# Moving mixes, add issues, rhs rounding and late products to other places in a fused token-mixing, attention and int8 FFN kernel

**Trace summary.** The page is one execution under the profiler, slowest core; times in us unless marked ns, Lnnn a source line. Parts: engine busy times, 40 slices in busy tenths (PEclk is TensorE's granted clock), DMA queues, the critical chain, the costliest instruction groups (busy, mean ns, idle before and its releaser), DMA issues.

```text
span 97.5 us, 2095 instructions
## 1 busy us (share of the span) xinstructions
PE 89.4 (92%) x682; PEld 82.5 (85%) x682; DVE 79.8 (82%) x217; ACT 75.5 (77%) x151; POOL 60.6 (62%) x105
## 2 busy tenths in 40 slices
PE   5999979999999999299999999999999799999960
PEld 5988789999859998299999999999999469879940
DVE  4282997799599999992989599999999999899680
ACT  1407966999898979984899999786689999898520
POOL 3000035985273747964279999981866896999930
PEclk9999999999999999999999999999999999999999
DMA  2999996599899999999979899982000033010374
GB/s 51 292 311 347 275 244 256 135 319 303 171 200 192 193 240 232 208 235 326 227 188 303 165 215 240 236 159 57 8 30 3 3 108 114 0 36 0 108 231 157
DMA packets 8137, 17.35 MB, mean 178 GB/s; under 512 B 855, under 2 KB 4799, under 8 KB 8127
## 3 DMA queue, kind: packets, MB, share of 16 engines
q0 software_dynamic: 2880, 10.49, 47.5%
q1 hardware_dynamic: 4815, 6.47, 21.4%
q10 hardware_dynamic: 432, 0.27, 1.3%
HBM read 14.81 MB, written 2.41 MB: 177 GB/s over the span
## 4 chain that ended last, share of the span: by engine, by line
PE 57%; DVE 19%; DMA 9%; issue 5%; POOL 4%; ACT 2%; POOLq 0%; DVEq 0%; ACTq 0%
DMA x_low<-x_dram 9%; PE h_ps L923 8%; PE h_ps L927 7%; PE h_ps L925 7%; PE h_ps L907 7%; DVE convT L798 5%; PE h_ps L1018 5%; DVE stats L717 4%; PE uvg_ps L989 3%; PE h_ps L1014 3%; PE acc_ps L1074 2%; PE xt_ps L973 2%; PE uvg_ps L1067 2%; PE xt_ps L1074 2%; DVE amax L828 2%
## 5 line engine op out<-in xcount | busy, mean ns | idle before, releaser
L923 PE MATMUL h_ps<-w_high,x_high 128*128 128x256 f32 x112 | 33.7, 301 | 2.4 <-DMA x_low<-x_dram 1.8
L927 PE MATMUL h_ps<-w_high,x_low 128*128 128x256 f32 x112 | 31.3, 279 | 0.0
L925 PE MATMUL h_ps<-w_low,x_high 128*128 128x256 f32 x112 | 31.3, 279 | 0.0
L409 POOL TENSOR_TENSOR rstd<-mv,exponent 128x2 f32<-128x2 f32 (+2 forms) x21 | 18.6, 916 | 16.0 <-DVE mv L720 16.0
L923 PEld LDWEIGHTS h_ps<-w_high,x_high 128*128 128x128 f32 x112 | 21.1, 188 | 3.3 <-ACT x_sb L653 2.1
L925 PEld LDWEIGHTS h_ps<-w_low,x_high 128*128 128x128 f32 x112 | 21.1, 188 | 0.2
L927 PEld LDWEIGHTS h_ps<-w_high,x_low 128*128 128x128 f32 x112 | 21.1, 188 | 0.0
L717 DVE BATCH_NORM_STATS2 stats<-h_ps 128x6 f32<-128x256 f32 (+1 forms) x36 | 13.8, 419 | 3.6 <-PE h_ps L1027 2.9
L798 DVE SCALAR_TENSOR_TENSOR convT<-xnT,conv_minus,convT 128x255 f32<-128x255 f32 (+1 forms) x24 | 13.3, 605 | 0.1
L445 POOL DMA_DIRECT2D x_low<-x_dram x10 | 9.1, 935 | 5.4 <-ACT x_low L541 5.4
L541 ACT ACTIVATE x_low<-x_high 128x1024 fp32r<-128x1024 f32 x10 | 10.6, 1062 | 0.7 <-DMA x_high<-x_dram 0.6
(11 more groups left out here) (121 smaller groups left out, 189.6 us busy)
## 6 DMA issues: line engine op xcount, KB each, us to landing
x_high<-x_dram POOLq DMA_DIRECT2D x10, 512.0 KB, 5.6
x_low<-x_dram POOLq DMA_DIRECT2D x10, 512.0 KB, 7.8
x_sb<-x_dram SPq DMA_DIRECT2D x4, 512.0 KB, 9.2
out_dram<-fin SPq DMA_DIRECT2D x8, 256.0 KB
x_sb<-x_dram SPq DMA_DIRECT2D x3, 256.0 KB, 4.2
par_sb<-par_dram SPq DMA_DIRECT2D x1, 325.0 KB, 8.8
txt_sb<-txt_dram SPq DMA_DIRECT2D x1, 308.0 KB
out_dram<-fin SPq DMA_DIRECT2D x4, 77.0 KB
```

What stands on the lines that cost most here:

```text
L409: nc.gpsimd.tensor_tensor(out_ap, var_ap, exponent[0:out_ap.shape[0], 0:out_ap.shape[1]], ALU.pow).then_inc(done, 1)
L923: nc.tensor.matmul(h_of(g)[:, t, :], x_high[:, g % RING, kc, at], w_high[:, kc, :], start=(kc == 0 and t == 0), stop=False, skip_group_che ...
L925: nc.tensor.matmul(h_of(g)[:, t, :], x_high[:, g % RING, kc, at], w_low[:, kc, :], start=False, stop=False, skip_group_check=True)
L927: last = nc.tensor.matmul(h_of(g)[:, t, :], x_low[:, g % RING, kc, at], w_high[:, kc, :], start=False, stop=(kc == KC - 1), skip_group_che ...
```

**Timings so far.**

| | before |
|---|---|
| median of 3 runs | 98.95 us (98.14 to 99.02) |
| span of the profiled execution | 97.5 us |
| TensorE matmul busy | 89.4 us (92%) |
| VectorE busy | 79.8 us (82%) |
| ScalarE busy | 75.5 us (77%) |
| GpSimd busy | 60.6 us (62%) |
| granted TensorE clock, 40 slices | 9 tenths or more in all |

**Computes.**

```python
h = einsum('bhid,oi,od->bho', x, weighted_sum, weight)      # x: 4 x 512 x 256 x 4
h = concatenate([h, txt], axis=1)                           # 512 + 77 rows
n = layernorm(h)
gate = sigmoid(relu(n @ gate_w1 + b1) @ gate_w2 + b2)
glob = gate * (n @ U_w) * cumsum(n @ V_w, axis=1)
conv = xpad[:-2]*cw[:,0] + xpad[1:-1]*cw[:,1] + xpad[2:]*cw[:,2]   # xpad: n, padded
h = h + conv + glob @ out_w + out_b
n2 = layernorm(h)
# rows of n2 and columns of rhs rounded to int8 by their absmax, multiplied, scaled back
h = h + int8_matmul(n2, rhs)
```

**Modification.** It writes other places into the two tables. New waits stand beside them: copying the text rows into a PSUM bank, and the first token product of a group in a reused bank, also wait until the items there are centred; the first convolution tap waits for its parameters; the warming matmuls wait for the last gate. The places count to the highest one in the tables plus one, which is 1042 after the change, so place 1042 itself is not reached. `x_slot(g)`, `ring(g)` and `wait_ring` stand for index arithmetic that was written out; with these values they give the same slots and the same waits. The load loop for further whole groups and the extra wait in `rhs_fold` do not act here.

```diff
 GROUP_AT = dict(
-    stats=(2, 6, 13, 23, 31, 40, 50, 57),
-    rstd=(0, 4, 8, 15, 21, 32, 41, 44),
-    norm=(4, 12, 21, 34, 46, 58, 71, 76),
-    turn=(209, 353, 433, 577, 705, 833, 1009, 1017),
-    move=(6, 15, 27, 36, 49, 61, 73, 79),
-    hidden=(241, 371, 497, 625, 755, 865, 1014, 1020),
-    relu=(9, 19, 37, 42, 60, 66, 78, 83),
-    sums=(10, 15, 27, 32, 44, 49, 60, 64),
-    gates=(-1, 385, -1, 642, -1, 897, -1, 1023),
-    mid=(8, 17, 32, 38, 59, 67, 75, 84),
-    tap0=(8, 16, 26, 30, 46, 51),
+    stats=(2, 7, 13, 23, 30, 39, 50, 56),
+    rstd=(0, 4, 9, 16, 22, 33, 41, 45),
+    norm=(5, 14, 23, 36, 47, 60, 72, 76),
+    turn=(209, 338, 450, 593, 722, 867, 1009, 1016),
+    move=(7, 17, 27, 39, 51, 62, 74, 80),
+    hidden=(241, 385, 497, 625, 756, 882, 1014, 1021),
+    relu=(12, 20, 35, 41, 59, 65, 81, 83),
+    sums=(8, 15, 24, 31, 46, 49, 60, 64),
+    gates=(-1, 401, -1, 628, -1, 897, -1, 1022),
+    mid=(8, 18, 31, 40, 56, 69, 75, 82),
+    tap0=(10, 14, 27, 33, 43, 53),
...
-    chip_low1=(-1, 3, 7),
+    chip_low1=(-1, 3, 9),
     cast=(-1, -1, -1, 1, 3, 7, 14, 20),
-    negate0=(-1, -1, -1, 11, 20, 26, 43, 50),
-    add0=(-1, -1, -1, 5, 9, 13, 23, 30),
-    negate1=(-1, -1, -1, 14, 23, 35, 45, 56),
-    add1=(-1, -1, -1, 6, 11, 18, 24, 35),
+    negate0=(-1, -1, -1, 10, 15, 26, 43, 50),
+    add0=(-1, -1, -1, 5, 8, 12, 23, 31),
+    negate1=(-1, -1, -1, 11, 22, 33, 45, 55),
+    add1=(-1, -1, -1, 6, 11, 17, 25, 32),
...
 ITEM_AT = dict(
-    mix=(451, 465, 594, 722, 724, 818, 1012, 1016, 1024, 1027, 1030, 1035),
+    mix=(449, 451, 563, 723, 755, 866, 1012, 1018, 1020, 1026, 1029, 1036),
...
-    turn=(609, 641, 753, 898, 1010, 1018, 1025, 1029, 1032, 1036, 1039, 1042),
+    turn=(561, 626, 737, 881, 929, 1013, 1024, 1030, 1032, 1035, 1037, 1040),
...
-    product=(643, 754, 945, 1013, 1019, 1022, 1031, 1034, 1037, 1040, 1041, 1043),
+    product=(627, 753, 817, 1010, 1017, 1025, 1028, 1033, 1034, 1038, 1039, 1041),
...
-TXT_AT = dict(turn=337, hidden=354, gates=369, stats=4, uv=12, norm=10, move=13, relu=16, sigmoid=18, rstd=2)
-RHS_AT = dict(turn=370, low=0, round=11, out=14, fold=22, fold_low=55, high=0, fold_high=63)
+TXT_AT = dict(turn=305, hidden=337, gates=369, stats=4, uv=11, norm=9, move=13, relu=16, sigmoid=19, rstd=2)
+RHS_AT = dict(turn=417, low=0, round=6, out=21, fold=28, fold_low=52, high=0, fold_high=66)
-WARM_AT = {1038: 7}
+WARM_AT = {1042: 7}
...
             def put_txt(b):
-                act.wait_ge(h2_ready, j if b < B - 2 else j - 1 if b < B - 1 else LAST - 1)
+                read = j if b < B - 2 else j - 1 if b < B - 1 else LAST - 1
+                act.wait_ge(h2_ready, read)
+                act.wait_ge(xc_ready, read)
...
             def tok(g, kc):
                 if g >= 4 and kc == 0:
-                    pe.wait_ge(h2_ready, ITEMS_PER_B * b + (half + 1 if half < HALVES - 1 else half + 2))
+                    read = ITEMS_PER_B * b + (half + 1 if half < HALVES - 1 else half + 2)
+                    pe.wait_ge(h2_ready, read)
+                    pe.wait_ge(xc_ready, read)
...
                 if place in WARM_AT:
                     pe.wait_ge(xnT_ready, GROUPS)
+                    pe.wait_ge(gate_ready, B)
                     keep_warm(xt_ps[:, 0:P], WARM_AT[place])
```

More of the change, by code:

```diff
@@ L27 @@
 GROUP_AT = dict(
-    stats=(2, 6, 13, 23, 31, 40, 50, 57),
-    rstd=(0, 4, 8, 15, 21, 32, 41, 44),
-    norm=(4, 12, 21, 34, 46, 58, 71, 76),
-    turn=(209, 353, 433, 577, 705, 833, 1009, 1017),
-    move=(6, 15, 27, 36, 49, 61, 73, 79),
-    hidden=(241, 371, 497, 625, 755, 865, 1014, 1020),
-    relu=(9, 19, 37, 42, 60, 66, 78, 83),
-    sums=(10, 15, 27, 32, 44, 49, 60, 64),
-    gates=(-1, 385, -1, 642, -1, 897, -1, 1023),
-    sigmoid=(-1, 22, -1, 44, -1, 68, -1, 85),
-    gated=(-1, 10, -1, 22, -1, 40, -1, 52),
@@ L39 @@
-    high=(24, 25, 47, 48, 69, 72, 88, 89),
-    low=(18, 19, 36, 37, 54, 56, 67, 71),
-    mid=(8, 17, 32, 38, 59, 67, 75, 84),
-    tap0=(8, 16, 26, 30, 46, 51),
-    tap2=(9, 17, 28, 35, 47, 52),
-    chip_high0=(-1, 1, 5),
-    chip_high1=(-1, 2, 7),
+    stats=(2, 7, 13, 23, 30, 39, 50, 56),
[4 more added lines that the diff above has]
+    hidden=(241, 385, 497, 625, 756, 882, 1014, 1021),
@@ L46 @@
+    relu=(12, 20, 35, 41, 59, 65, 81, 83),
+    sums=(8, 15, 24, 31, 46, 49, 60, 64),
+    gates=(-1, 401, -1, 628, -1, 897, -1, 1022),
+    sigmoid=(-1, 21, -1, 44, -1, 67, -1, 85),
+    gated=(-1, 10, -1, 24, -1, 40, -1, 54),
+    high=(24, 25, 48, 49, 71, 73, 87, 88),
+    low=(17, 18, 35, 38, 54, 57, 67, 71),
+    mid=(8, 18, 31, 40, 56, 69, 75, 82),
+    tap0=(10, 14, 27, 33, 43, 53),
+    tap2=(12, 16, 29, 34, 44, 55),
+    chip_high0=(-1, 1, 4),
+    chip_high1=(-1, 2, 6),
     chip_low0=(-1, 1, 5),
-    chip_low1=(-1, 3, 7),
+    chip_low1=(-1, 3, 9),
@@ L48 @@
     cast=(-1, -1, -1, 1, 3, 7, 14, 20),
-    negate0=(-1, -1, -1, 11, 20, 26, 43, 50),
-    add0=(-1, -1, -1, 5, 9, 13, 23, 30),
-    negate1=(-1, -1, -1, 14, 23, 35, 45, 56),
-    add1=(-1, -1, -1, 6, 11, 18, 24, 35),
+    negate0=(-1, -1, -1, 10, 15, 26, 43, 50),
+    add0=(-1, -1, -1, 5, 8, 12, 23, 31),
+    negate1=(-1, -1, -1, 11, 22, 33, 45, 55),
+    add1=(-1, -1, -1, 6, 11, 17, 25, 32),
 )
 ITEM_AT = dict(
-    put=(-1, -1, 33, -1, -1, 57, -1, -1, 82, -1, -1, 94),
-    conv=(449, 450, 593, 721, 723, 817, 1011, 1015, 1021, 1026, 1028, 1033),
@@ L66 @@
-    turn=(609, 641, 753, 898, 1010, 1018, 1025, 1029, 1032, 1036, 1039, 1042),
-    ints=(41, 51, 64, 70, 74, 80, 87, 93, 95, 99, 102, 103),
-    product=(643, 754, 945, 1013, 1019, 1022, 1031, 1034, 1037, 1040, 1041, 1043),
-    out=(33, 41, 53, 59, 62, 68, 74, 76, 78, 80, 81, 82),
-    fin=(28, 33, 42, 47, 50, 55, 65, 67),
-)
-TXT_AT = dict(turn=337, hidden=354, gates=369, stats=4, uv=12, norm=10, move=13, relu=16, sigmoid=18, rstd=2)
-RHS_AT = dict(turn=370, low=0, round=11, out=14, fold=22, fold_low=55, high=0, fold_high=63)
+    put=(-1, -1, 34, -1, -1, 61, -1, -1, 79, -1, -1, 94),
@@ new lines @@
+    conv=(433, 434, 562, 721, 754, 865, 1011, 1015, 1019, 1023, 1027, 1031),
+    mix=(449, 451, 563, 723, 755, 866, 1012, 1018, 1020, 1026, 1029, 1036),
+    stats=(19, 20, 26, 37, 41, 47, 58, 62, 63, 69, 74, 78),
+    rstd=(13, 19, 28, 30, 34, 46, 48, 51, 52, 57, 67, 70),
+    centre=(29, 32, 37, 53, 57, 64, 78, 86, 89, 92, 96, 101),
+    keep=(28, 30, 42, 52, 58, 63, 77, 91, 95, 98, 100, 103),
+    scale=(22, 25, 32, 40, 45, 51, 61, 66, 70, 72, 75, 79),
+    round=(15, 18, 26, 35, 38, 44, 50, 56, 59, 61, 64, 68),
@@ new lines @@
+    lscale=(21, 29, 37, 42, 43, 47, 53, 60, 63, 66, 69, 71),
+    turn=(561, 626, 737, 881, 929, 1013, 1024, 1030, 1032, 1035, 1037, 1040),
+    ints=(38, 46, 54, 68, 70, 84, 90, 93, 97, 99, 102, 104),
+    product=(627, 753, 817, 1010, 1017, 1025, 1028, 1033, 1034, 1038, 1039, 1041),
+    out=(36, 42, 48, 59, 65, 68, 73, 76, 77, 80, 81, 82),
+    fin=(27, 36, 39, 49, 55, 58, 62, 65),
+)
+TXT_AT = dict(turn=305, hidden=337, gates=369, stats=4, uv=11, norm=9, move=13, relu=16, sigmoid=19, rstd=2)
@@ L75 @@
+RHS_AT = dict(turn=417, low=0, round=6, out=21, fold=28, fold_low=52, high=0, fold_high=66)
 DIAG_AT = 3
-WARM_AT = {1038: 7}
+WARM_AT = {1042: 7}
 FIN_ON_DVE = 8
 ACC_TWO = 7
-PLAIN = 1
-BY_DMA = 3
+PLAIN = (0,)
+CHIP = (1, 2)
+FIRST_AFTER = 2
 RING = 3
@@ L269, in early_fusion_kernel @@
         LOADS = [(0, 1, 2, 4, 6, KC), (0, KC // 2, KC)] + [(0, KC // 2, KC)] * (GROUPS - 2)
-        x_loaded = [[sem(f"x_loaded{g}_{n}") for n in range(len(LOADS[g]) - 1)] for g in range(BY_DMA)]
+        WHOLE = sorted(PLAIN + CHIP)
+        SPLIT = [g for g in range(GROUPS) if g not in PLAIN]
+        BY_DMA = [g for g in SPLIT if g not in CHIP]
+        x_loaded = {g: [sem(f"x_loaded{g}_{n}") for n in range(len(LOADS[g]) - 1)] for g in WHOLE}
         ws_loaded = [sem(f"ws_loaded{c}") for c in range(CB)]
@@ L355, in early_fusion_kernel, with x_slot, ring, wait_ring @@
         fin_dve = sem("fin_dve")
+        def x_slot(g):
+            return WHOLE.index(g) % X_SLOTS
+        def ring(g):
+            return SPLIT.index(g) % RING
+        def wait_ring(eng, g):
+            if SPLIT.index(g) >= RING:
+                eng.wait_ge(tok_done, SPLIT[SPLIT.index(g) - RING] + 1)
         def load_x(eng, g, n):
             k = slice(LOADS[g][n], LOADS[g][n + 1])
+            if WHOLE.index(g) >= X_SLOTS:
+                eng.wait_ge(tok_done, WHOLE[WHOLE.index(g) - X_SLOTS] + 1)
             src = x[g - 1, :, k, :] if g else x0[k, :, :].rearrange("k p t -> p k t")
-            eng.dma_start(x_sb[:, g % X_SLOTS, k, :], src).then_inc(x_loaded[g][n], 16)
+            eng.dma_start(x_sb[:, x_slot(g), k, :], src).then_inc(x_loaded[g][n], 16)
         HALF_KC = [slice(0, KC // 2), slice(KC // 2, KC)]
         def turn_of(g):
-            return 16 * ((g - BY_DMA) // RING + 1)
+            return 16 * len([e for e in BY_DMA if e <= g and ring(e) == ring(g)])
         wt_ps = [ps[:, 0:D] for ps in (xt_ps, uvg_ps, qt_ps, h_ps[3])]
```

(61 more changed lines are left out.)

**Effect.** Slower: a run takes 2.5% more time than it did.

| | before | after |
|---|---|---|
| median of 4 runs | 98.98 us | 101.3 us |
| ratio after / before, 95% interval | | 1.0248 [1.0163, 1.0333] |
| span of the profiled execution | 97.5 us | 99.8 us |
| from the start of the last high-part token matmul to the end of the span | 25.5 us | 27.6 us |

The change makes the kernel 2.5% slower, and at least 1.6% by the interval.

The account below looks back on a forecast made before the run. The prediction took the core as close to bound by TensorE, busy 92% of the span. It summed 98.95 - 1.6 + 1.7 - 0.5 = 98.45, rounded to 98.4 us, range 96.6 to 100.1.

Parts of the forecast that it names:

- the warming matmuls: In the tail: never issued after the change; they filled 1.56 us, of which turn 10 could use about 0.5 us: -0.5 us.
- TensorE's gaps in three places: Group 4, groups 2 and 3, and the tail: -1.6, +1.7 and -0.5 us; instructions the same apart from fourteen.
- The wait of group 4: Group 4's first matmul: add for the low half of x issued near 27 to 28 us, 1.76 us wait gone, about -1.6 us.
- The stall of groups 2 and 3: VectorE's second low half of group 2 late, TensorE waiting some 1.2 us; with group 1's hidden matmul delay, +1.7 us together.
- the hidden product of group 1: Delayed another 0.5 us by negations of groups 3 and 4 ahead of text relu and sigmoid on ScalarE; part of +1.7 us.
- The strongest way to slower: Groups 2 and 3 stall twice as priced, and the add of group 4's second half the new wait: 100.2 us; slower 0.25.

**Why the prediction was wrong.**

**The outcome.** 98.4 us was predicted, 96.6 to 100.1 us, with one chance in four for slower by over 1%. It took 101.3 us against 98.98 us, ratio 1.0248. The main cause is the new order of the tail, the last 25 us of the kernel, after the token products: with the places of the tail alone put back on all engines, and the other moves left in, the kernel took 98.3 us against 98.71 us, ratio 0.9963 [0.9914, 1.0011]. In the traces the tail lasts 25.5 us before, 27.6 us after and 25.6 us with it put back. Which of its stages cost how much is read from traces below and in part stays open.

**The step that failed most: the tail was priced by its warming matmuls alone.** The prediction gave the tail one term, -0.5 us for the warming matmuls that are never issued, and took it that only TensorE's gaps in three places could change. The order of the other stages there was put at nothing without a reason of its own, though 75 of them got other places, on engines that were nearly full: between 75 and 86 us of the trace before, VectorE and ScalarE were each busy 10.3 of 11 us and TensorE 10.0. It measured +2.1 us. About 1.3 us of it arise before the mix of item 9, the first item of the last batch. That mix starts 0.14 to 0.15 us after the end of a VectorE subtraction, which gives the low part of its gated product, and this subtraction starts 0.66 us later and takes 0.65 us longer than before. Two changes of order lie ahead of it. Text item 8, the text rows of the third batch, was moved ahead of the last group's chain on all four engines: on ScalarE the copy of its text rows and the keeping of item 6 stand ahead of the last group's move (the copy of its turned rows out of PSUM) and the relu of the group before, so that the last group's hidden product starts at 78.98 us in place of 77.70. And VectorE's output of item 4 was moved behind the last group's sums, which puts GpSimd's final add of that item beside the subtraction. The other 0.8 us come after that mix; about 0.5 us of them go from the trace when VectorE takes the statistics of item 10 ahead of the output of item 6 again, though no ratio resolves it.

**Why single waits misled.** Two of the delays that the trace after shows, TensorE's wait for the last text copy and the late hidden product of the last group, were taken away, and nothing was gained. With two of TensorE's turns put back the wait of 1.05 us for the last text copy went, and the ratio stayed at 1.0269. With ScalarE's seven places around the last group put back alone the kernel took 101.66 us, and in its trace the taps of item 8 waited 1.39 us for the text copy on TensorE; with TensorE's order put back too, VectorE's statistics of item 8 waited 1.08 us for its mix, with the last group's running sum behind them, and the ratio was 1.0301. With the places of item 8 put back on VectorE and GpSimd as well, and with the turns and the statistics of item 10, the tail fell to 26.8 us, the ratio was 1.0213, and the mix of item 9 came 12.28 us after the last token matmul in place of 11.28 with the whole tail put back. Of this 1.0 us, 0.14 are a later start of the subtraction ahead of it and 0.86 its longer duration, with the final add of item 4 beside it. An engine issues in its fixed order, so here a place moved back on one engine was paid on another whose order had not moved with it. The Trainium skill says the same of VectorE, ScalarE and GpSimd: in "Perfetto Trace Analysis", section "Tensor Engine Instruction (MATMUL, LD_WEIGHTS)", their execution queues are strictly first in, first out. The trace agrees: the running sum stood behind the waiting statistics for those 1.08 us. How the 0.66 us of the later start divide between item 8 and the output of item 4 stays open, and no run moved the final add alone.

**The wait of group 4 (predicted -1.6 us).** Right as a mechanism: the negation five places earlier lets the add that makes the low half of x be issued at 29.55 in place of 32.14 us, and the wait of 1.76 us is gone. The issue was forecast at 27 to 28 us; it came later because the issue of a casting load ahead of it on the GpSimd queue stood 3.33 us for TensorE's matmuls and took from 28.47 to 29.55. It brought no time at the end. Group 4 starts 1.15 us earlier and the last token matmul 0.25 us later than before, so 1.4 us went in between: 0.6 us into a new wait of TensorE for VectorE's taps at 53.6 us, at the end of 3.7 us of taps without a break, and some 0.2 us into the turn of item 4, which now stands ahead of that matmul (68.80 us, 72.78 before). The rest shows in no wait that the profile lists.

**The stall of groups 2 and 3 (predicted +1.7 us).** It did not come. The second low half of group 2 was forecast to start near 22.9 and end near 24.1 us, with TensorE wanting it at 22.3. The 2.9 us of work did go ahead of it on VectorE, but it ran from 22.13 to 23.36: the first low half started at 17.11 us in place of 17.59, and an idle 0.2 us ahead of the statistics of group 1 was filled. TensorE for its part started group 2 at 20.14 us in place of 19.48, did the text turns first and reached the second half at 23.63 us without idling. The 0.5 us that the hidden product of group 1 was to come late did not show either: it started at 29.78 us, 9.64 us after group 2 (9.66 before), with no wait ahead of it. TensorE waited once, 0.20 us at 29.00 for a low half of group 3. From the start of group 2 to that of group 4 TensorE took 19.66 us, and 19.71 us before if the 1.76 us of waiting are taken off.

**The warming matmuls (predicted -0.5 us).** Left out of the kernel before, they change the time by a ratio of 0.9989 [0.9947, 1.0031]. The turn behind them waits 1.04 us for the rounding of item 10 instead, and starts 0.34 us earlier, counted from the last token matmul, in place of 0.5. The tail in that trace is 0.3 us shorter; the interval allows 0.5 us only at its edge.

**The other side.** The strongest way to slower was given as 100.2 us by a doubled stall in groups 2 and 3. It was slower by another way, in the tail, for which the prediction had no term.

**What to carry to other kernels.**

Where several engines are over 90% busy in a stage, an order that looks neutral is not: price each moved stage by what stands behind it on its own engine, up to the next operation that another engine waits for, and compare the chain to one named landmark on all engines (here the mix of item 9) before and after. A gain early in a kernel is only kept if no nearly full engine stands between it and the end; ask which one is next. To find a cause in a reordering, put back one stretch of time on all engines at once before trying single places, since orders are coupled and half of a pair gained nothing here (ratios 1.0269 to 1.0301, against 1.0248 with none put back).

**What the runs showed that I had not expected.**

VectorE's subtraction of 32x256 elements takes 0.42 us in the kernel before and with the tail put back, but 1.07 us in the changed kernel and 1.28 us with item 8 back behind the last group's chain, where GpSimd's final add of item 4 had started ahead of it (83.04 us against 83.52, and 82.00 against 82.27). In both it ended 0.28 us after that add. It is so in all the profiles: in the eight kernels in which the add runs beside it the subtraction takes 0.79 to 1.52 us, in the three in which the add ran long before it takes 0.42. This fits the Trainium skill, "SBUF — State Buffer", section "SBUF: two separate sides": VectorE, with two SBUF inputs, and a GpSimd operation that reads SBUF take turns on a shared pair of ports, held for the whole instruction by whichever starts first. The agreement is not exact: 0.28 us is less than the 0.42 us that the subtraction takes alone, so by the records it was not held up whole. As the mix of item 9 starts right behind this subtraction, a GpSimd addition that the mix does not need seems to stand on its path by its place; no run moved it alone to show that.
